# Causal attention block: the row maximum as two BF16 rows that open each score unit, denominators in four 32-column groups, and VectorE's first two units of a tile in one sum

## The edit

The row maximum is kept as two BF16 rows, a high part and the BF16 rest (`max_high`, `max_low`), which four transfers instead of two place in rows 0 and 1 of each head's half of `shift`; `first_rows` has ones in both rows, so that one BF16 product adds both. This product is now the first of a unit instead of the fourth, behind the unit's wait for the exponentials. The chunk that stood ahead of the first unit of a pair is issued behind that product, inside the unit; in the last pair of units of a full row of blocks a chunk of small width moves from the first place to the second. The denominators of a tile come from four matmuls with 32 weight columns and 256 moving columns, in place of two with 64 and 512; ScalarE copies 256 columns of them instead of 512, and four transfers instead of two spread them. Where VectorE's first unit of a tile was copied to `sum_dve` and the second added, one addition now takes both. The output weights' high halves get an allocation of their own, since `shift` is now BF16.

```diff
--- before.py
+++ after.py
@@ -29,6 +29,7 @@
 NB = TILE // P
 EPS = 1e-5
 STAGES = 3
+DEN = TILE // 2
 LOADS = 2
 PARTS = 4
 LOWEST = -3.0e38
...
@@ -103,7 +104,7 @@
                                 ).then_inc(filled, 1)
     pool.wait_ge(filled, 15)
     for h in range(2):
-        nc.gpsimd.memset(halves(consts["first_row"][h * H:h * H + 1, :]), 1.0).then_inc(filled, 1)
+        nc.gpsimd.memset(consts["first_rows"][h * H:h * H + 2, :], 1.0).then_inc(filled, 1)
     pool.wait_ge(filled, 17)
 
 
...
@@ -456,7 +458,10 @@
                 def take_first_rows():
 
                     dve.wait_ge(lead["max_turned"], 1)
-                    nc.vector.tensor_copy(max_rows[:], rowwise[:, 0, 0:P]).then_inc(lead["max_rows_ready"], 1)
+                    nc.vector.tensor_copy(max_high[:], rowwise[:, 0, 0:P]).then_inc(lead["max_high_ready"], 1)
+                    dve.wait_ge(lead["max_high_ready"], 1)
+                    nc.vector.tensor_tensor(max_low[:], rowwise[:, 0, 0:P], max_high[:], ALU.subtract
+                                            ).then_inc(lead["max_rows_ready"], 1)
 
                 def tile(T, u, ahead, loads, first=False):
                     for g in range(1, GROUPS, 2):
...
@@ -526,7 +531,7 @@
             elif s == nb * t:
                 want = "B.s" if t else "..."
             else:
-                want = "s.B" if t else "..B"
+                want = ".sB" if t else "..B"
             pools = {"B": big, "s": small, ".": None}
             plan.append([[pools[w].pop(0)] if pools[w] else [] for w in want])
     assert not big and not small, (len(big), len(small))
@@ -625,7 +630,9 @@
     pool_adds = dve_ops = 0
     for n in range(2 * PAIRS):
         for s, (t, j) in enumerate(units):
-            if dve_adds(n, s):
+            if dve_adds(n, s) and j == first_dve(n, t) < NB * t:
+                freed[n, s] = ("dve", dve_ops + 1)
+            elif dve_adds(n, s):
                 dve_before[n, s] = dve_ops
                 dve_ops += 1
                 freed[n, s] = ("dve", dve_ops)
@@ -658,7 +665,7 @@
         tail["dve_ops"] = dve_ops
         split = [lead["split"], sb("split1", [P, 4, L], F32R)]
         k_hi, k_lo, q_hi, q_lo = ([split[u][:, i, :] for u in range(2)] for i in range(4))
-        shift = [lead["shift"], sb("shift1", [P, L], F32R)]
+        shift = [lead["shift"], sb("shift1", [P, L], BF16)]
         v_in = [lead["v_in"], sb("v_in1", [P, KB, P])]
         raw = [lead["raw"][:, i, :, :] for i in range(LOADS)]
         probs = [sb(f"probs{i}", [P, 2, TILE]) for i in range(PR)]
@@ -670,7 +677,8 @@
         wo_halves = [slice(0, KC // 2), slice(KC // 2, KC)]
         WO_SLOTS = (4, 5)
         PART_SLOTS = [U - 16 + 3 * p for p in range(PARTS)]
-        part_max, neg_max, max_rows = lead["part_max"], lead["neg_max"], lead["max_rows"]
+        part_max, neg_max = lead["part_max"], lead["neg_max"]
+        max_high, max_low = lead["max_high"], lead["max_low"]
         scores = [ps(f"scores{i}", [P, 2, TILE]) for i in range(2)]
         ring = ps("ring", [P, RING, TILE])
         o_acc = ps("o_acc", [P, TILE])
@@ -729,8 +737,9 @@
                 def invert(n, t):
 
                     wait_apart(sp, den_copied, n * TI + t + 2, o_stored, 1)
-                    for h in range(2):
-                        sp.dma_start(den_spread[:, h, :], den_row[h * D:h * D + 1, :].rearrange(
+                    for c in range(4):
+                        h, half = divmod(c, 2)
+                        sp.dma_start(den_spread[half * D:(half + 1) * D, h, :], den_row[c * P // 4:c * P // 4 + 1, :].rearrange(
                             "o (p i) -> o p i", i=NB)).then_inc(den_moved, 16)
 
                     wait_apart(sp, inverted, n * TI + t + 1, o_stored, 1)
@@ -758,8 +767,9 @@
 
                     wait_apart(sp, max_rows_ready, m + 1, shift_cleared, 2)
                     for h in range(2):
-                        sp.dma_start(halves(shift[u][h * D:h * D + 1, :]).rearrange("o (b i) -> o b i", i=P),
-                                     halves(max_rows[h * KB:(h + 1) * KB, :])).then_inc(max_placed[u], 16)
+                        for i, rows in enumerate((max_high, max_low)):
+                            sp.dma_start(shift[u][h * D + i:h * D + i + 1, :].rearrange("o (b i) -> o b i", i=P),
+                                         rows[h * KB:(h + 1) * KB, :]).then_inc(max_placed[u], 16)
 
                 def item(pair, u, following, second, previous=True):
                     n = pair * 2 + u
@@ -802,13 +812,13 @@
 
             @block.tensor
             def _(pe):
-                def score_unit(n, u, s):
+                def score_unit(n, u, s, between=()):
                     t, j = units[s]
                     if s == 0:
 
                         pe.wait_ge(split_lo, n * LOS + LOS)
 
-                        pe.wait_ge(max_placed[u], (n - u) * 16 + 32)
+                        pe.wait_ge(max_placed[u], (n - u) * 32 + 64)
 
                     pe.wait_ge(exp_done, n * U + s + 1)
                     off = off_of(t, j)
@@ -816,11 +826,16 @@
                     queries = slice(t * TILE + lo, (t + 1) * TILE)
                     keys = slice(j * P, (j + 1) * P)
                     diagonal = j >= NB * t
-                    for term, (a, b) in enumerate(((k_hi, q_hi), (k_hi, q_lo), (k_lo, q_hi), (None, shift))):
+                    for h in range(2):
+                        nc.tensor.matmul(scores[s % 2][:, h, lo:TILE], consts["first_rows"][head(h), :],
+                                         shift[u][head(h), queries], start=True, stop=False)
+                    for k in between:
+                        chunk(n + 1, 1 - u, k)
+                    for term, (a, b) in enumerate(((k_hi, q_hi), (k_hi, q_lo), (k_lo, q_hi))):
                         for h in range(2):
-                            lhs = consts["first_row"][head(h), :] if a is None else a[u][head(h), keys]
-                            last = nc.tensor.matmul(scores[s % 2][:, h, lo:TILE], lhs, b[u][head(h), queries],
-                                                    start=(term == 0), stop=(term == 3 and not diagonal))
+                            last = nc.tensor.matmul(scores[s % 2][:, h, lo:TILE], a[u][head(h), keys],
+                                                    b[u][head(h), queries], start=False,
+                                                    stop=(term == 2 and not diagonal))
                     if diagonal:
                         for side in range(2):
                             cols = slice(off + side * D, off + (side + 1) * D)
@@ -892,21 +907,24 @@
                     pe.wait_ge(dve_added, sum_ready[n, t])
                     ring_free(now, before)
                     denom = ring[:, ring_banks["denom", t][0], :]
-                    for h in range(2):
-                        last = nc.tensor.matmul(denom[head(h), :], consts["ones"][:, 0:D],
-                                                sum_dve[t % 2][:, h, :], start=True, stop=True)
+                    for c in range(4):
+                        h, half = divmod(c, 2)
+                        cols = slice(half * DEN, (half + 1) * DEN)
+                        last = nc.tensor.matmul(denom[c * P // 4:(c + 1) * P // 4, 0:DEN], consts["ones"][:, 0:P // 4],
+                                                sum_dve[t % 2][:, h, cols], start=True, stop=True)
                     last.then_inc(denom_made, 1)
 
                 def item(pair, u, following, previous=True):
                     n = pair * 2 + u
                     for s in range(0, U, 2):
                         places = plan[s // 2] if following else ((), (), ())
+                        assert s + AHEAD < U or not any(places)
                         for e in range(2):
-                            for k in places[e]:
-                                chunk(n + 1, 1 - u, k)
                             ahead = s + e + AHEAD
                             if ahead < U:
-                                score_unit(n, u, ahead)
+                                for k in places[1] if e else ():
+                                    chunk(n + 1, 1 - u, k)
+                                score_unit(n, u, ahead, () if e else places[0])
                             elif following:
                                 score_unit(n + 1, 1 - u, ahead - U)
                         for k in places[2]:
@@ -972,8 +990,8 @@
                 def copy_denominators(n, t):
 
                     act.wait_ge(denom_made, n * TI + t + 1)
-                    act.wait_ge(den_moved, (n * TI + t) * 32 + 1)
-                    denom = ring[:, ring_banks["denom", t][0], :]
+                    act.wait_ge(den_moved, (n * TI + t) * 64 + 1)
+                    denom = ring[:, ring_banks["denom", t][0], 0:DEN]
                     nc.scalar.copy(den_row[:], denom).then_inc(den_copied, 1)
 
                 def item(pair, u, following, previous=True):
@@ -1026,16 +1044,24 @@
                 def take_rows(m):
 
```

(65 more changed lines are left out.)

## The program it belongs to

```python
n = layernorm(x)
q, k, v = split(n @ W_qkv, 3)                       # per head: 2048 x 64
score = q @ k.T / 8, masked above the diagonal
x = x + (softmax(score) @ v, heads joined) @ W_out
W2 = W + up_aux @ (lora_up @ (lora_down @ down_aux))
x = x + layernorm(x) @ W2.T + b
```

## Baseline

| | |
|---|---|
| median of 3 runs | 1906.17 us (1901.45 to 1908.81) |
| the profiled execution | 1901.56 us, span 1899.6 us |
| TensorE (PE) busy | 1829.7 us, 96% |
| VectorE (DVE) busy | 1281.1 us, 67% |
| GpSimd (POOL) busy | 978.3 us, 51% |
| ScalarE (ACT) busy | 806.0 us, 42% |
| granted TensorE clock, mean | 0.994 |

### Profiler output for the unedited kernel

How to read it: one execution, slowest core, us unless ns; L and a number is a source line. 1 busy time by engine, 2 the same in 40 slices (tenths; PEclk the granted TensorE clock), 3 DMA queues, 4 the chain that set the end, 5 groups by cost and what they waited for, 6 DMA issues and landing times. The chain is left out here.

```text
span 1899.6 us, 34290 instructions
## 1 busy us (share of the span) xinstructions
PE 1829.7 (96%) x13464; PEld 1123.3 (59%) x13464; DVE 1281.1 (67%) x2123; ACT 806.0 (42%) x982; POOL 978.3 (51%) x532
## 2 busy tenths in 40 slices
PE   7999998999999999999999999999999999998998
PEld 5877776555555555555555555555555555555897
DVE  5365652868676767776777768686767676747565
ACT  3222113454545454545454454545454545454221
POOL 1011001667665858575665656666758585746211
PEclk9999999999999999999999999999999999999999
DMA  5646445212121212212121312121212121023551
GB/s 208 224 179 232 167 156 210 68 36 78 47 67 47 73 46 68 62 58 68 46 74 45 82 49 79 35 79 45 69 47 73 47 68 52 24 74 106 178 190 56
DMA packets 150782, 171.33 MB, mean 90 GB/s; under 512 B 44618, under 2 KB 91744, under 8 KB 150624
## 3 DMA queue, kind: packets, MB, share of 16 engines
q1 hardware_dynamic: 150624, 169.15, 28.2%
HBM read 97.02 MB, written 71.57 MB: 89 GB/s over the span
## 5 line engine op out<-in xcount | busy, mean ns | idle before, releaser
L1017 DVE TENSOR_REDUCE f_part_max<-b_ring 128x1 f32<-128x512 f32 (+3 forms) x1200 | 674.6, 603 | 300.5 <-PE b_ring L850 205.4
L948 ACT ACTIVATE b_probs<-b_scores 128x1024 f32<-128x1024 f32 (+3 forms) x640 | 566.9, 898 | 614.2 <-PE b_scores L822 347.8
L1123 POOL TENSOR_TENSOR b_sum_pool<-b_sum_pool,b_probs 128x1024 f32<-128x1024 f32 x237 | 569.7, 2404 | 32.1 <-POOL b_sum_pool L1123 0.5
L1123 POOL TENSOR_TENSOR b_sum_pool<-b_probs 128x1024 f32<-128x1024 f32 x48 | 115.1, 2397 | 320.5 <-ACT b_probs L948 197.4
L822 PE MATMUL b_scores<-f_split 64*128 64x512 f32 (+2 forms) x1920 | 267.8, 381 | 10.5 <-ACT b_probs L948 8.7
L822 PE MATMUL b_scores<-b_split 64*128 64x512 f32 (+2 forms) x1920 | 267.7, 381 | 2.9 <-ACT b_probs L948 2.7
L886 PE MATMUL b_o_acc<-b_probs,f_v_in 128*64 128x512 f32 (+3 forms) x1280 | 270.2, 543 | 0.0
L886 PE MATMUL b_o_acc<-b_probs,b_v_in 128*64 128x512 f32 (+3 forms) x1280 | 269.0, 541 | 0.6 <-ACT b_probs L948 0.6
L1049 DVE TENSOR_TENSOR g_sum_dve<-g_sum_dve,b_probs 128x768 f32<-128x768 f32 (+3 forms) x243 | 233.8, 962 | 34.4 <-ACT b_probs L948 26.4
L822 PEld LDWEIGHTS b_scores<-b_split 64*128 64x128 f32 x1920 | 164.7, 185 | 51.3 <-issue 21.2
L822 PEld LDWEIGHTS b_scores<-f_split 64*128 64x128 f32 x1920 | 166.6, 186 | 47.4 <-issue 18.9
(11 more groups left out here) (135 smaller groups left out, 2293.2 us busy)
## 6 DMA issues: line engine op xcount, KB each, us to landing
f_raw<-k_t SPq DMA_DIRECT2D x32, 512.0 KB, 4.8
f_raw<-q_t SPq DMA_DIRECT2D x32, 512.0 KB, 5.8
g_recip<-r_t SPq DMA_DIRECT2D x128, 128.0 KB, 3.0
o_t<-g_o_norm SPq DMA_DIRECT2D x64, 256.0 KB, 2.0
q_t<-a_stage_a SPq DMA_DIRECT2D x32, 256.0 KB, 2.4
q_t<-a_stage_d SPq DMA_DIRECT2D x32, 256.0 KB, 2.0
k_t<-a_stage_a SPq DMA_DIRECT2D x32, 256.0 KB, 2.0
k_t<-a_stage_d SPq DMA_DIRECT2D x32, 256.0 KB, 2.0
```

The lines of the kernel that those rows point to most:

```text
L948: nc.scalar.activation(probs[s % PR][:, :, off:], scores[s % 2][:, :, off:], ACT.Exp, scale=scale).then_inc(exp_done, 1)
L1017: nc.vector.tensor_reduce(part_max[:, h, ib, c:c + 1], rowwise[h][:, 0:width], AX.X, ALU.max).then_inc(chunk_reduced, 1)
L1123: nc.gpsimd.tensor_tensor(sum_pool[:], first, probs[s % PR][:], ALU.add).then_inc(pool_added, 1)
```

## Forecast, written ahead of the run

The prediction took TensorE to set the time in the attention stage. Denominators -22, BF16 product first -10, ring freed sooner -3 and extra subtraction and transfers +1 summed to -34 us, giving 1872 us, range 1848 to 1899.

## Measured

Run time stayed within half a per cent, down by 0.22%.

The changed kernel takes 1900.61 us (median of 20 runs, 1897.39 to 1907.64) beside 1904.9 us before (20 runs, 1901.12 to 1910.27): a ratio of 0.9978, 95% interval 0.997 to 0.9987. So it is faster by about 4 us, where 34 us were forecast, and the time lies outside the range.

The account below looks back on a forecast made before the run.

Parts of the forecast that it names:

- TensorE sets the time in the attention stage, so the change counts by the TensorE time it removes.: Attention stage, 400 to 1700 us: TensorE waits 16.1 us for VectorE to free the ring, and for little else.
- Denominators: 0.96 to 0.62 us per tile, 22 us in all.: Each tile's denominator matmuls: four groups of 256 columns save 0.34 us over 64 tiles, 22 us.
- BF16 product first in the unit: 10 us.: Score units: FP32R weights load under the light BF16 product, saving 0.03 us for each of 320 pairs, 10 us.
- VectorE's reductions free the ring sooner: 3 us.: VectorE in tiles with t > 0: one copy fewer, so 3 us of TensorE's 16.1 us ring waits go.
- The extra subtraction and transfers cost 1 us in all.: The 15 later items: their extra subtraction and transfers add about 1 us in all.
- The chunk inside the unit: Pairs of units: exponentials' wait ahead of the chunk, ring's wait inside, cost 0.05 us more each; rival 1922 us, slower 0.08.
- denominators bound by their issue: Denominator matmuls: the eight instructions are issue-bound and save nothing; part of the rival at 1922 us, chance of slower 0.08.

## Review

### Why the prediction was wrong

The forecast was 34 us less; 4 us less was measured. Main cause: TensorE saved its time, but the time went into waits for VectorE to free the ring, the three PSUM banks that take the chunks of the next item's scores (16.1 us before, 54.1 us after, between 400 and 1700 us). The largest part of this that a run pins down is the change's own two extra transfers per tile: with the denominators spread by two transfers instead of four, and nothing else altered, the changed kernel took 1889.56 us, 0.99 of before instead of 0.9978, so 11 us (by the medians) to 15 us (by the ratios) of the gain had been lost there. Part of that was TensorE's clock, which fell behind the longest waits.

- **TensorE sets the time in the attention stage, so the change counts by the TensorE time it removes.** This step failed. It was read from a list with only 16.1 us of waits for the ring. With only VectorE's reductions cut to half of their columns, the kernel before took 1844.68 us, 64 us less, at unchanged TensorE work. Short waits for the ring were counted as busy: from one group's start to the chunk's it was 0.37 us, and 0.07 with the shorter reductions, and no idle time was shown. TensorE and VectorE were tied together by the ring, and a saving on one side turned into waiting. The Trainium skill, "Perfetto Trace Analysis", section "Identifying the Most-Contended Engine", says that matmul busy time is a poor measure of how close TensorE is to its limit. Its reason is that pipelined instructions look smaller in the trace; here the error went the other way, since waiting was counted in.

- **Denominators: 0.96 to 0.62 us per tile, 22 us in all.** Right in mechanism and nearly in size: 0.57 us was measured, so 64 x 0.39 = 25 us. The four groups of 32 columns do run side by side: at the 0.226 us that an FP32 instruction of 256 columns takes on the whole array, eight one after another would need 1.8 us. That fits the Trainium skill, "TensorE: Matmul & The Clock Gate", section "Part 3: Packing small matmuls — row/col tiling", by which matmuls at different places of the array run concurrently.

- **BF16 product first in the unit: 10 us.** The sign was right and the size too small. With shorter reductions in both kernels and the shown waits taken off, the changed kernel's TensorE work per item is 82.17 us against 85.17: 3.0 us, of which four denominators are 1.6. The other 1.4 us, 22 us over 16 items, is the rest of the change on TensorE: the BF16 product, its place and the chunk's place. No run has one of these alone, so whether it comes from weights that load under the BF16 product, as the forecast had it, is not shown.

- **VectorE's reductions free the ring sooner: 3 us.** Wrong in sign. VectorE is busy 1244.7 us instead of 1281.1, and yet the waits for it rose by 38 us. Its busy time as a whole doesn't tell when a bank comes free: that hangs on the length of the reduction (half as many columns gave 64 us) and on what stands ahead of it in VectorE's order. No run has the merged addition alone, so what it gave is open.

- **The extra subtraction and transfers cost 1 us in all.** This sum counted the maximum's rows once per item, and left out that every tile's denominators now need four transfers. Four issues take 2.40 us on the queue instead of 1.14. For an item's first tile they start late anyway, behind a store of the output; the reciprocal stands in VectorE's order ahead of an addition and a reduction, and in one item it held them by 1.91 us and TensorE by 2.78. The kernel before, with only these transfers split into four, got slower by 6 to 7 us (1.0036, 1.0021 to 1.0051). The Trainium skill, "DMA: Bandwidth & Descriptors", section "Rules for kernel authors", advises one 128-partition transfer over two to disjoint halves of the partitions. Its reason is that both halves share the same DMA engines; the advice agrees with this case, where the cost that shows is the issues on the queue.

- **The clock was left out of the sum.** The granted clock over a whole run was 0.987 to 0.992 in the changed kernel and 0.991 to 0.995 before. In the changed kernel it fell to the lower level four times in the attention, each time right behind a wait of TensorE of 1.84 to 2.49 us, at about 1.3 us each, 5 us in all (an estimate from the stretches with and without such a fall). Not every long wait did this: the longest, 2.78 us, was followed by none. With the denominators in two transfers no wait for the ring was over 1.3 us, and the clock stayed up from 400 to 1700 us.

- **The chunk inside the unit** was named as a way to a slower kernel. It does cost, but little: with the chunk ahead of the unit again, the changed kernel took 1897.04 us, 0.9948 of before (0.9931 to 0.9964), 4 to 6 us less, and 83 of its 137 ring waits were gone. The other half of that rival, denominators bound by their issue, is refuted by the 0.57 us.

The account, in us per item, from the mean of 14 items. The TensorE work is what is left with shorter reductions and the shown waits taken off (for the changed kernel with two transfers for the denominators and two for the maximum's rows); the hidden waits are what else the shorter reductions removed.

```
            TensorE work   hidden waits   shown waits   clock      sum
before          85.17          2.94           1.52       0        89.63
changed         82.17          2.66           4.46       0.28     89.57
```

So 3.0 us are saved, about 48 us over the 16 items, and 2.9 us of them come back as shown waits. Of the 44 us between the saving and the 4 us seen in the time, 11 to 15 come back with two transfers and 4 to 6 with the chunk ahead, each tried alone. The remaining 23 to 29 are waits for the ring; how much of them is the reductions' length and how much the order of work on VectorE and the queue stays open. Shorter reductions alone don't set the gain free. With them alone the changed kernel took 1879.25 us, 35 us more than the kernel before with the same reductions: the waits at the first unit of an item, for the maximum's rows, had risen to 36.6 us, and the granted clock had fallen to 0.978 to 0.982. With two transfers for the denominators and two for the maximum's rows besides, it took 1832.56 us, 8 to 12 us less than the kernel before with the shorter reductions, and 17.6 us of its waits were for the maximum's rows.

### What to carry to other kernels

Before crediting time saved on the busiest engine, measure start to start across the points where it waits for a buffer: with modelled ends, an engine "98% busy" with 16 us of ring waits on the list gave 64 us when the engine that frees the buffer was relieved. Ask of every wait in the program order of the engine that frees that buffer (here a reciprocal behind a small transfer) whether it comes later or its data does, since whatever stands behind it is held too. A change that splits a result over more partitions should still be moved by as few transfers as before; here one access pattern for two rows was worth 11 to 15 us. And compare the granted clock of the two kernels, since new waits can lower it and add to their own cost.

### What the runs showed that was not expected

- Four FP32 matmuls with 32 weight columns and 256 moving columns, eight instructions with as many weight loads, took 0.57 us from start to start of the next work, near half of the 0.96 us of two with 64 and 512. Twice as many instructions cost at most 0.09 us over the half.
- The issue of a small transfer took about 0.6 us of the queue and didn't get shorter with half the size: two of 2 KB each 1.14 us, four of 1 KB each 2.40 us.
- A shorter reduction moved the limit at once to another place: in the changed kernel with half the columns reduced, the waits at the first unit of an item, for the maximum's rows, rose from 0.7 to 36.6 us.
- A stop of TensorE can cost more than its length: six instructions that took 1.05 us ahead of a wait of 2.49 us took 1.79 us behind it, at the lower clock. In the halved changed kernel this made about 16 us.
